# A first tile with an order of its own, x statistics in pairs of tiles, and 22 unused transposes on TensorE

## The diff under test

- The x tiles are loaded, and their statistics taken, in groups (0), (1), and then pairs. Tile 1 is loaded ahead of the v block of the weights. The statistics of pair g = i // 2 + 2 are taken on VectorE in even iterations i = 2, 4, ..., 12, ahead of `scan_max` and `scale_o`.
- TensorE runs tile 0 in a list of its own: 12 transposes of the identity into an unused part of PSUM (`att[:, 3, 0:P]`), the transposes of x, 10 more unused ones, q, k and now also v projections, the transposes of x of tile 1, and then the transposes of q and k of tile 0.
- ScalarE and VectorE get start-up lists in an order to match: two of the four q/k weight blocks are split ahead of x, the v block's low half comes before the rotation of q, and w_proj is split on ScalarE at the start. VectorE's half of the w_proj split now stands ahead of `scale_o` of tile 0.

```diff
--- before.py
+++ after.py
@@ -151,14 +151,14 @@
         ds_ok e12_ok rk_ps one_ok rows_ok val_ok last_ok inv_ps tab_set step m_idg m_xg m_xT m_xhi m_xlo m_gu m_silu m_h m_hT
         m_hhi m_hlo m_y m_yok m_sc held held_x held_y""".split()
         s = {n: sem(n) for n in names}
-        x_in = [sem(f"x_in{g}") for g in range(4)]
+        groups = [(0, 1), (1, 2)] + [(a, a + 2) for a in range(2, B, 2)]
+        x_in = [sem(f"x_in{g}") for g in range(len(groups))]
         wq_in = [sem(f"wq_in{k}") for k in range(KD)]
         wlo_ok = [sem("wlo_even"), sem("wlo_odd")]
         wv_in = sem("wv_in")
         wp_in = sem("wp_in")
         wraw_in = [sem("wraw_in0"), sem("wraw_in1")]
-        groups = [(0, 1), (1, 4), (4, 10), (10, B)]
         block = stack.enter_context(nc.Block())
         def schedule(body, last):
@@ -333,17 +333,18 @@
             sp.dma_start(xres[:, 0:1, :], xv[:, 0:1, :]).then_inc(x_in[0], 16)
             for k in range(KD):
                 sp.dma_start(wqkv_raw[:, k, 0:2 * D], w_qkv[k * P:(k + 1) * P, 0:2 * D]).then_inc(wq_in[k], 16)
-            sp.dma_start(wqkv_raw[:, :, 2 * D:], w_qkv[:, 2 * D:].rearrange("(k p) n -> p k n", p=P)).then_inc(wv_in, 16)
             def x_group(g):
                 a, b = groups[g]
                 sp.dma_start(xres[:, a:b, :], xv[:, a:b, :]).then_inc(x_in[g], 16)
             x_group(1)
+            sp.dma_start(wqkv_raw[:, :, 2 * D:], w_qkv[:, 2 * D:].rearrange("(k p) n -> p k n", p=P)).then_inc(wv_in, 16)
+            x_group(2)
             sp.dma_start(wproj_raw, w_proj.rearrange("(k p) n -> p k n", p=P)).then_inc(wp_in, 16)
             sp.dma_start(wg_sb[:], wgT).then_inc(s["wg_in"], 16)
             sp.dma_start(wu_in[:], wkv_wu).then_inc(s["w_tab_in"], 16)
-            x_group(2)
-            x_group(3)
+            for g in range(3, len(groups)):
+                x_group(g)
             sp.wait_ge(s["zero_ok"], 1)
             sp.dma_start(x3_dram[B * P:B * P + P, :], o_sb[:]).then_inc(s["spare_out"], 16)
             sp.dma_start(out[B * P:B * P + P, :], o_sb[:]).then_inc(s["spare_out"], 16)
@@ -542,8 +543,28 @@
             at_ones = at["ones"][:, 0:HD]
+            def keep_busy(n):
+                for k in range(n):
+                    pe.transpose(att[:, 3, 0:P], idm, idm)
+
+            def first_tile():
+                keep_busy(12)
+                turn_x(0)
+                keep_busy(10)
+                proj_q(0)
+                proj_k(0, 0)
+                proj_k(0, 1)
+                proj_v(0)
+                turn_x(1)
+                turn_q(0)
+                turn_k(0)
+
             def body(i, at):
-                at(0, turn_x)
+                if i == 0:
+                    first_tile()
+                    return
+                if i > 1:
+                    at(0, turn_x)
                 at(1, score)
                 at(0, proj_q)
                 at(4, turn_y)
@@ -684,10 +705,11 @@
                 wait_prev(act, s["v_ps"], t)
                 nc.scalar.activation(xnT_hi[:].rearrange("p k n -> p (k n)"), t0[:], ACT.Copy).then_inc(s["xhi"], 1)
-            def split_qkv():
-                for k in range(KD):
-                    act.wait_ge(wq_in[k], 16)
-                    nc.scalar.activation(wqkv_hi[:, k, 0:2 * D], wqkv_raw[:, k, 0:2 * D], ACT.Copy).then_inc(s["wsplit_act"], 1)
+            def split_qk(k):
+                act.wait_ge(wq_in[k], 16)
+                nc.scalar.activation(wqkv_hi[:, k, 0:2 * D], wqkv_raw[:, k, 0:2 * D], ACT.Copy).then_inc(s["wsplit_act"], 1)
+
+            def split_v():
                 act.wait_ge(wv_in, 16)
                 nc.scalar.activation(wqkv_hi[:, :, 2 * D:], wqkv_raw[:, :, 2 * D:], ACT.Copy).then_inc(s["wsplit_act"], 1)
@@ -751,7 +773,26 @@
                     nc.scalar.activation(wexp[:, 0, 0, q * WQ:(q + 1) * WQ], wraw[:, q * WQ:(q + 1) * WQ],
                                          ACT.Copy).then_inc(s["whi_ok"], 1)
+            def start_up():
+                split_qk(0)
+                split_qk(1)
+                take_x(0)
+                split_qk(2)
+                split_qk(3)
+                rstd(1)
+                split_v()
+                split_proj()
+                take_x(1)
+                take_q(0)
+                take_k(0)
+                rstd(2)
+                take_v(0)
+
             def body(i, at):
+                if i < 2:
+                    if i == 1:
+                        start_up()
+                    return
                 at(4, ratios)
                 at(4, over_old)
                 at(2, lambda t: exps(t, 0))
@@ -763,6 +804,8 @@
                 at(2, lambda t: take_prob(t, 0))
                 at(2, lambda t: exps(t, 3))
                 at(2, lambda t: take_prob(t, 1))
+                if i > 2 and i % 2 == 1 and i // 2 + 2 < len(groups):
+                    rstd(i // 2 + 2)
                 at(1, take_q)
                 at(2, lambda t: take_prob(t, 2))
                 at(5, take_x3)
@@ -773,15 +816,8 @@
                 at(3, take_kT)
                 at(4, invert_den)
                 at(0, take_x)
-                if i == 0:
-                    split_qkv()
-                    rstd(1)
                 at(1, take_v)
                 at(2, take_o)
-                if i == 1:
-                    split_proj()
-                if i in (2, 3):
-                    rstd(i)
                 if i == B + 2:
                     first_expert((0, 1))
                 if i == B + 3:
@@ -979,16 +1015,23 @@
                                     wexp[:, 0, 0, q * WQ:(q + 1) * WQ].bitcast(F32), ALU.subtract).then_inc(wlo_ok[q % 2], 1)
             def start_up():
+                def rest_qk(k):
+                    rest(k + 1, wqkv_lo[:, k, 0:2 * D], wqkv_raw[:, k, 0:2 * D], wqkv_hi[:, k, 0:2 * D])
+
+                rest_qk(0)
+                rest_qk(1)
                 split_x(0)
-                for k in range(KD):
-                    rest(k + 1, wqkv_lo[:, k, 0:2 * D], wqkv_raw[:, k, 0:2 * D], wqkv_hi[:, k, 0:2 * D])
+                rest_qk(2)
+                rest_qk(3)
                 stats(1)
+                norm_x(1)
+                rest(KD + 1, wqkv_lo[:, :, 2 * D:], wqkv_raw[:, :, 2 * D:], wqkv_hi[:, :, 2 * D:])
                 rope_cos(0, 0, "q_ps", "ropeq_a")
                 rope_sin(0, 0, "ropeq_b")
-                rest(KD + 1, wqkv_lo[:, :, 2 * D:], wqkv_raw[:, :, 2 * D:], wqkv_hi[:, :, 2 * D:])
-                norm_x(1)
                 rope_cos(0, 1, "k_ps", "ropek_a")
                 rope_sin(0, 1, "ropek_b")
+                stats(2)
+                split_x(1)
             def body(i, at):
                 if i == 1:
@@ -997,7 +1040,8 @@
                 if i == 3:
                     tables()
                 at(0, norm_x)
-                at(1, split_x)
+                if i > 2:
+                    at(1, split_x)
                 at(4, gaps_w)
                 at(5, numerator)
                 at(2, lambda t: maxes(t, 0))
@@ -1025,14 +1069,13 @@
                     first_rest((2, 3))
                     top(0, B - 1)
                 at(5, take_scores)
+                if i > 1 and i % 2 == 0 and i // 2 + 2 < len(groups):
+                    stats(i // 2 + 2)
                 at(3, scan_max)
+                if i == 2:
+                    rest(KD + 2, wproj_lo, wproj_raw, wproj_hi)
                 at(2, scale_o)
                 at(3, gaps)
-                if i == 2:
-                    rest(KD + 2, wproj_lo, wproj_raw, wproj_hi)
-                    stats(2)
-                if i == 3:
-                    stats(3)
             schedule(body, 5)
```

## The computation

```python
def _L0_attn_ref(x, w_qkv, w_proj):
    Bc, Lc, Dc = x.shape
    scale = 1.0 / np.sqrt(HD)
    qkv = (x @ w_qkv).reshape(Bc, Lc, 3, H, HD)
    q, k, v = (qkv[:, :, 0], qkv[:, :, 1], qkv[:, :, 2])
    q = rope(jnp.transpose(q, (0, 2, 1, 3)), Lc)
    k = rope(jnp.transpose(k, (0, 2, 1, 3)), Lc)
    v = jnp.transpose(v, (0, 2, 1, 3))
    att = jnp.einsum('bhqd,bhkd->bhqk', q, k) * scale
    att = jax.nn.softmax(att, axis=-1)
    out = jnp.einsum('bhqk,bhkd->bhqd', att, v)
    out = jnp.transpose(out, (0, 2, 1, 3)).reshape(Bc, Lc, Dc)
    return out @ w_proj
...
x = x + _L0_attn_ref(_layernorm(x, axis=-1), L0_attn_w_qkv, L0_attn_w_proj)
x = x + _L0_xattn_ref(16, 128, 512, L0_xattn_w, L0_xattn_u, _layernorm(x, axis=-1), ctx_2048)
x = x + _L0_ffn_ref(_layernorm(x, axis=-1), L0_ffn_Wg, L0_ffn_W1, L0_ffn_W2, L0_ffn_W3)
```

## The kernel as it stood

| what | value |
|---|---|
| median of 3 runs | 708.49 us (708.35 to 708.73) |
| profiled execution, its own time | 708.78 us |
| its span, first to last instruction | 706.8 us |
| TensorE busy in the span | 604.8 us (86%) |
| VectorE, ScalarE, GpSimd busy | 452.8, 364.5, 261.8 us |
| granted TensorE clock, mean of the span | 0.924 |
| TensorE busy in 210 to 230 us, a stretch of mid-pipeline | 19.57 of 20 us, clock 1.00 |
| VectorE, ScalarE busy in the same stretch | 17.30, 15.79 us |
| TensorE busy in 20 to 25 us | 1.12 of 5 us, clock 0.74 |
| TensorE busy in 25 to 30 us | 4.04 of 5 us, clock 0.58 |
| first product of the q projection of tile 0 starts | 10.82 us |
| one 128x512 product in the chain of waits, at clock 1.00 | 0.23 to 0.24 us |

### Profiler output for the unedited kernel

The page is one execution under the profiler, slowest core; times in us unless marked ns, Lnnn a source line. Parts: engine busy times, 40 slices in busy tenths (PEclk is TensorE's granted clock), DMA queues, the critical chain, the costliest instruction groups (busy, mean ns, idle before and its releaser), DMA issues.

```text
span 706.8 us, 15358 instructions
## 1 busy us (share of the span) xinstructions
PE 604.8 (86%) x4588; PEld 521.5 (74%) x4589; DVE 452.8 (64%) x895; ACT 364.5 (52%) x833; POOL 261.8 (37%) x255
## 2 busy tenths in 40 slices
PE   4679799999999999999864334999999999999981
PEld 3457578888878788888742333899999999999980
DVE  4564788889888888988877893435353554545330
ACT  4355577787887778888764201414242432424120
POOL 1221231233323123332221041456474855657521
PEclk9899899999999999999975555999999999999996
DMA  9600011110111111011411401456565757565442
GB/s 321 239 1 1 1 45 46 62 60 32 60 47 56 50 61 62 31 60 47 187 60 60 145 26 31 115 138 145 140 157 129 190 104 196 124 151 88 76 60 30
DMA packets 24398, 64.21 MB, mean 91 GB/s; under 512 B 2977, under 2 KB 2977, under 8 KB 22305
## 3 DMA queue, kind: packets, MB, share of 16 engines
q1 hardware_dynamic: 15984, 43.96, 18.0%
q0 software_dynamic: 8368, 19.67, 15.1%
HBM read 45.00 MB, written 18.61 MB: 90 GB/s over the span
## 4 chain that ended last, share of the span: by engine, by line
PE 77%; issue 9%; DVE 7%; DMA 3%; POOL 1%; ACT 1%; SPq 0%; POOLq 0%; DVEq 0%; ACTq 0%
PE qk_ps L396 11%; PE qk_ps L398 11%; PE qk_ps L397 10%; PE t L402 7%; PE vp L396 4%; PE vp L397 4%; PE vp L398 4%; PE att L482 4%; PE att L397 3%; PE att L398 3%; PE att L396 3%; PE att L487 3%; PE att L474 2%; PE qk_ps L402 2%; PE att L493 2%
## 5 line engine op out<-in xcount | busy, mean ns | idle before, releaser
L396 PE MATMUL qk_ps<-wbig,xnT_hi 128*128 (+1 forms) x424 | 156.1, 368 | 17.4 <-issue 14.3
L397 PE MATMUL qk_ps<-wbig,xnT_hi 128*128 (+1 forms) x424 | 148.7, 351 | 0.0
L398 PE MATMUL qk_ps<-wbig,xnT_lo 128*128 (+1 forms) x424 | 148.6, 350 | 0.0
L396 PEld LDWEIGHTS qk_ps<-wbig,xnT_hi 128*128 128x128 f32 x424 | 81.9, 193 | 24.7 <-issue 20.4
L398 PEld LDWEIGHTS qk_ps<-wbig,xnT_lo 128*128 128x128 f32 x424 | 81.7, 193 | 6.1
L248 POOL TENSOR_TENSOR yT<-num,rden 128x512 f32<-128x512 f32 x16 | 20.6, 1290 | 175.5 <-issue 143.2
L397 PEld LDWEIGHTS qk_ps<-wbig,xnT_hi 128*128 128x128 f32 x424 | 82.3, 194 | 4.3
L642 ACT ACTIVATE scratch<-att,nb 128x128 f32<-128x128 f32 x256 | 73.3, 392 | 1.9 <-DVE nb L848 1.7
L805 ACT ACTIVATE kT<-qk_ps 128x352 f32<-128x352 f32 x37 | 17.2, 465 | 102.2 <-PE qk_ps L398 102.2
L1170 DVE TENSOR_TENSOR qT<-qk_ps,kT 128x352 f32<-128x352 f32 x37 | 19.4, 525 | 75.9 <-ACT kT L805 75.9
L307 POOL DMA_INDIRECT y_out<-o_sb,ids_out x37 | 59.0, 1594 | 6.0 <-issue 5.7
(11 more groups left out here) (189 smaller groups left out, 1446.2 us busy)
## 6 DMA issues: line engine op xcount, KB each, us to landing
wraw<-w_moe SPq DMA_DIRECT2D x16, 1088.0 KB, 5.3
vT<-ctxT SPq DMA_DIRECT2D x16, 256.0 KB, 2.7
ctx_rows<-ctx SPq DMA_DIRECT2D x16, 256.0 KB, 2.9
y_out<-xres SPq DMA_DIRECT2D x16, 256.0 KB, 2.1
x3n_rows<-x3n SPq DMA_DIRECT2D x16, 256.0 KB, 2.0
xres<-x SPq DMA_DIRECT2D x2, 1536.0 KB, 13.8
scratch<-w_qkv SPq DMA_DIRECT2D x4, 512.0 KB, 7.2
scratch<-w_qkv SPq DMA_DIRECT2D x1, 1024.0 KB, 10.7
```

What stands on the lines that cost most here:

```text
L396: pe.matmul(dst, hi[:, k, :], w_hi, start=first, stop=False)
L397: pe.matmul(dst, hi[:, k, :], w_lo, start=False, stop=False)
L398: return pe.matmul(dst, lo[:, k, :], w_hi, start=False, stop=last)
```

## Expected

TensorE was taken to set the pace in mid-pipeline. Gains of 6.8 us in the first tile, about 9 us of waits and 4 us of clock, about 20 us less 1.5 us, gave 690.0 us, range 685.0 to 698.0 us.

## On the chip

Run time went down by 2.7%.

The changed kernel takes 689.64 us (687.34 to 690.60, four runs) against 708.49 us: 18.85 us less, a ratio of 0.9729 with a 95% interval of 0.9705 to 0.9753. The prediction was 690.0 us in a range of 685.0 to 698.0 us. The profiled execution took 687.34 us, with a span of 685.6 us, 21.2 us shorter than that of before.

The account below looks back on a forecast made before the run.

Parts of the forecast that it names:

- TensorE sets the pace, so what is saved early reaches the end: Mid-pipeline: TensorE bounds the kernel, so gains come only in the first 90 us, where it waits, and should last.
- The first tile: scores at 24.5 us, 6.8 us less: Tile 0: earlier v weights and a v projection hidden behind the rotations move the scores from 31.26 to near 24.5 us.
- The later waits: about 9 us of waits and 4 us of clock: Later iterations: TensorE's idle 5.44 and 4.29 us and the slow products behind them return about 9 and 4 us.
- The pairs fit in the wait for kT: VectorE, each iteration: pairs of about 1.4 us each fall into its wait for kT, 2.1 us long.
- the strongest way to a slower kernel: Seven q projections pushed out about 1.4 us each, clock costing 2.6 us more: 28 us, ending at 716 us; slower: 0.03.
- The allowance of 1.5 us: Taken off the gain of about 20 us for one clock fall in tile 0's new waits or an ill-fitting pair.

## Afterwards

### Why the prediction was right

**The main cause.** The change takes away waits of TensorE in the first 80 us; in the first tile it does so by letting work overlap that stood in a row before. The block of scores of tile 3 starts at 78.00 us instead of 98.18 us, and the 20.18 us between them are still there at tile 15. Of these, 6.80 us come from the order of the first tile. The other 13.38 us (0.40 us of them by the scores of tile 1) come mostly from taking the statistics of x in pairs of tiles: lots of six, 3.65 us each on VectorE, no longer stand ahead of the q projections of tiles 2 and 3, and TensorE's waits there fall from 5.44 and 4.29 us to 0.35 and 0.33 us. These lines of the timeline before show the first of the two waits:

```profile
45.66 2.28 DVE L829 TENSOR_TENSOR wbig<-scratch,wbig 128x2048 fp32r<-128x2048 f32 x1
47.15 0.60 ACT L685 ACTIVATE xnT_hi<-t 128x512 fp32r<-128x512 f32 x1 [2.12 <-PE t L402]
47.86 3.65 DVE L821 BATCH_NORM_STATS2 bst<-xres 128x6 f32<-128x512 f32 x6
...
52.87 0.68 DVE L871 TENSOR_TENSOR xnT_lo<-t,xnT_hi 128x512 fp32r<-128x512 f32 x1
...
53.65 0.77 PE L396 MATMUL qk_ps<-wbig,xnT_hi 128*128 128x512 f32 x1 [5.44 <-issue]
```

The high half of x is there at 47.75 us, but VectorE, behind the low half of w_proj and the statistics, computes the rest of x only at 52.87 us, and TensorE starts behind it. The two parts were also timed apart: with the later part alone (the pairs, and the low half of w_proj ahead of the scaling of o) the kernel took 695.57 us against 707.74 us (ratio 0.9833, interval 0.9815 to 0.9851), and with the first tile alone 701.53 us (ratio 0.9918, interval 0.9897 to 0.9939). The two gains of 12.2 and 6.2 us add up to 18.4 us, near the 18.85 us of the whole. Whether lots of six would have done harm in the new place too, ahead of the step that waits for kT, was not tried, so the runs do not part the size of the lots from their place.

**TensorE sets the pace, so what is saved early reaches the end.** Right. The step from the scores of tile 3 to those of tile 4 is 20.67 us in both kernels, and TensorE is busy for 19.57 of 20 us in mid-pipeline in both.

**The first tile: scores at 24.5 us, 6.8 us less.** Right in its mechanism, and they start at 24.46 us in the trace. That the number fits to 0.04 us is in part luck: this is the fastest execution, and in the traces of the kernel without the unused transposes, with 16 more of them, and with the low half of w_proj late, which have the same first tile otherwise, the scores start at 24.72, 24.92 and 25.20 us. The prediction put the gain down to two things, the earlier low half of the v weights and a v projection hidden behind the rotations. Putting the v projection back behind the transposes of q and k made the scores 3.8 us later, counted from the start of the split of the first weight block, and the kernel took 693.22 us. The other 3.0 us of the 6.8 us were not timed apart. In the two traces 1.46 us of them lie ahead of that split, which starts at 6.91 instead of 8.37 us. ScalarE no longer does x first, but the start also depends on when the block lands, and in five more kernels with the new list it was 7.09 to 8.07 us. The last 1.55 us lie behind that split. The chain of waits before has these pieces on the way to the scores:

```profile
19.64 2.20 DVE wbig L829
21.84 1.40 DVE xn L835
23.24 0.60 DVE wraw L854
23.84 0.67 DVE wraw L862 x2
...
24.65 1.27 POOL wraw L269
...
27.08 0.43 PE vp L396
```

The chain after has these:

```profile
16.73 2.30 DVE wbig L865
...
19.07 0.50 PE vp L397
...
22.61 0.60 ACT xnT_hi L706
23.21 0.49 ACT qT L696
```

Before, the rotation of k (L854, L862, L269) waited on VectorE for the low half of the v weights and for the normalisation of tile 1, and the v projection came behind all of them. After, the rotations run beside the v projection (GpSimd is done with q at 21.73 us and with k at 22.97 us), and the chain goes through the low half, the v projection and ScalarE. So the v projection is hidden in the sense that the two overlap, and it is now the v weights that set the start of the scores.

**The later waits: about 9 us of waits and 4 us of clock.** Right. The waits went from 5.44 and 4.29 us to 0.35 and 0.33 us, 9.05 us together. The steps between the scores of tiles 1, 2 and 3 shrank by 6.37 and 6.61 us, which leaves 3.93 us for the clock. That fits the 6 to 7 and 13 to 14 products behind the two waits of before that took about 0.2 us longer than at full speed. It had been at 1.2 GHz behind each wait, with products of 0.43 us, and stays at 2.4 GHz now, with 0.23 us. The mean granted clock was 0.83 in 50 to 60 us and 0.85 in 70 to 80 us, and it is 1.00 in both stretches now. The Trainium skill says in "TensorE: Matmul & The Clock Gate", in "What's actually happening", that the default state is throttled and that activity releases it; these traces agree, with 0.43 us behind a wait of 5.44 us and 0.23 us behind one of 0.35 us.

**What of the first wait was the low half of w_proj.** The prediction named it together with the statistics and did not split the two. With that step alone put back, the wait ahead of the q projection of tile 2 was 1.66 instead of 0.35 us and the kernel took 690.69 us. With the statistics in lots of six put back as well it was 5.42 us. So the six-tile statistics were the larger cause, and at the second wait there was no weight split beside them.

**The pairs fit in the wait for kT.** Right for the four pairs in 90 to 330 us. In that stretch VectorE's wait for kT shrank from 24.1 to 18.7 us over twelve iterations, and behind each of these pairs VectorE still had 0.65 us left. The pairs of iterations 2 and 4 had no such wait to fill, and did no harm either: the waits of TensorE behind them were 0.35 and 0.33 us. This is also why the strongest way to a slower kernel, seven q projections pushed out with a fall of the clock behind each, did not come about: TensorE's waits ahead of those projections stayed at 0.37 us or less.

**The allowance of 1.5 us.** The prediction took it off for a fall of the clock in the new waits of tile 0, or for a pair that does not fit. Neither came about. The products behind the scores of tile 0 take 0.23 us, and no pair made TensorE wait longer. In the traces nothing has to be taken off: the gain is 20.19 us at the scores of tile 15 and 21.2 us over the span. The 18.85 us are smaller because the traced execution of the changed kernel is 2.30 us below its median, and the traced one of before 0.29 us above its own. So it is luck that 1.5 us off gives the median. Where the slower executions of the changed kernel spend those 2.30 us is in no trace. Two stretches are seen to vary between the traces of this case: the start of the split of the first weight block (6.91 to 8.07 us with the new list), and the time from the scores of tile 15 to the end of the span, in code that the change does not touch (360.2 us before, 359.2 us after, and 358.3 to 360.3 us over the six kernels that were made from the two). The cause of either was not looked into.

**The unused transposes.** The prediction gave them no term, and that holds. Without them the kernel took 688.51 us (687.58 to 689.68) against 689.64 us (687.34 to 690.60), ratios of 0.9735 and 0.9729 to the kernel before. With 16 more of them the clock was at 2.4 GHz from the first q product on, and the kernel took 687.69 us, a ratio of 0.9726. The time that TensorE won in the q and k projections went into its wait for the low half of the v weights, which grew from 0.4 to 1.8 us.

### What to carry to other kernels

When one engine sets the pace in the steady part, look for its waits in the first iterations, and ask which engine's list put one-time work (statistics of many tiles, a weight split) between it and its next input. Cut that work into pieces no longer than an idle time that the same engine has in every iteration anyway; here four pieces of about 1.4 us went into waits of about 2 us and cost nothing. Before keeping TensorE busy for the sake of its clock, check what the first real products will wait for: where the arrival and the split of the weights set the end of the start-up, a faster clock only lengthens that wait.

### What the runs showed of the hardware that was not expected

- The 22 transposes did bring the clock up: the last ten took 1.36 us together, where the first twelve took 2.82 us. But TensorE then sat idle for 2.35 us, and the q projection began at 1.2 GHz all the same. With one and the same list for the first tile, 8 of the 24 q and k products ran at 1.2 GHz in the changed kernel and 14 in the kernel with the new first tile alone, where TensorE had been idle for 2.97 us, and the scores came only 0.37 us later, counted from the first weight split. A wait of 1.66 us, in the kernel with the low half of w_proj late, did not bring the clock down.
- The first weight block's split began between 6.91 and 8.07 us in the six kernels with the new start-up lists, with the same loads ahead of it, and each time ScalarE had been waiting for the DMA. The scores of tile 0 kept a distance of 17.4 to 17.9 us to it in all kernels that have the changed first tile with its v projection in place. So 1.2 us of scatter in a DMA's landing is carried into the start of the pipeline.
- A wait costs more than its length when the clock falls behind it: 5.09 us less wait gave 6.37 us, and 3.96 us less gave 6.61 us.
- Before, GpSimd's step of the rotation of q took 3.17 us (from 19.79 us), beside VectorE's low half of the v weights (19.56 us, 2.28 us), and VectorE's normalisation of tile 1 behind it took 1.49 us. In the changed kernel the same two operations took 1.30 and 0.55 us, with the low half already done at 19.02 us. The normalisation lies on the chain to the scores of tile 0 before, with 1.40 us. Whether the overlap is what stretched them was not tested.
